# First normalisation's mean and variance moved from VectorE to two accumulating ScalarE passes; product banks awaited one by one; last two weight chunks issued ahead of the first transposes

## What was changed

Three things. Each tile of the first normalisation gets `sum_rows` (ScalarE copy with an accumulated row sum), `minus_mean` (VectorE, one column), a ScalarE square with an accumulated row sum, and then the centring as before; its VectorE statistics go. A group or small bank that served the weight product is awaited by `product_room` alone, not with all 14 parts. SyncE issues weight chunks 22 and 23 before the transposes of tiles 0 and 1. With these come some moves in the order of the queues: `latents(1)` ahead of product 7 in block 0, `score_bias` ahead of `add_product(n, 7)`, `minus_mean(t + 5)` and `sum_rows(t + 5)` at the end of a block.

```diff
+        rsum = sb("rsum", 8, F32)
+        rsqr = sb("rsqr", 8, F32)
...
             def group_room(k):
                 if k >= 2:
                     pe.wait_ge(v_group, k - 1)
                 else:
-                    pe.wait_ge(a_mh, 14)
-                    pe.wait_ge(v_ml, 14)
+                    product_room(1, k)
             def small_room(u):
                 k = SMALL[u]
                 if k < 2:
-                    pe.wait_ge(a_mh, 14)
-                    pe.wait_ge(v_ml, 14)
+                    product_room(1, 2 + k)
                     return ub[k % 2]
...
# TensorE, the loop over blocks
-                behind(n, 7)
                 if n == 0:
                     latents(1)
-                    behind(0, 3)
+                behind(n, 7)
                 if n < LAST:
                     norms(n + 1)
                     scores(n + 1, 0)
-                if n:
-                    behind(n, 3)
+                behind(n, 3)
                 behind(n, 4)
...
# VectorE
+            def minus_mean(t):
+                s = t % 8
+                ve.wait_ge(a_su, t + 1)
+                ve.tensor_scalar_mul(nm[1][:, s:s + 1], rsum[:, s:s + 1],
+                                     -1.0 / C).then_inc(v_nm[1], 1)
             def low_centred(k, t):
+                if k == 1:
+                    ve.wait_ge(a_qs, t + 1)
+                    ve.tensor_scalar(ve_[1][:, s:s + 1], rsqr[:, s:s + 1], 4.0 / C, 4.0 * EPS,
+                                     ALU.mult, ALU.add).then_inc(v_ve[1], 1)
+                    ve.wait_ge(a_hi[1], t + 1)
+                    ve.scalar_tensor_tensor(st[:, o + C:o + 2 * C], xt(t), nm[1][:, s:s + 1],
+                                            st[:, o:o + C], ALU.add,
+                                            ALU.subtract).then_inc(v_lo[1], 1)
+                    return
...
             def first_norm(t):
-                statistics(1, t)
+                minus_mean(t)
                 low_centred(1, t)
...
                 if n:
                     add_product(n - 1, 4)
-                    if n < LAST:
-                        statistics(1, t + 3)
+                    if i == 0:
+                        low_centred(1, t + 3)
                 if i >= 1:
                     low_exponentials(n, 1)
                 if n:
                     statistics(3, t - 2)
-                    if n < LAST:
+                    if n < LAST and i:
                         low_centred(1, t + 3)
...
                 if n + 2 <= LAST:
-                    statistics(1, t + 4)
+                    minus_mean(t + 4)
                 add_product(n, 6)
...
                 add_product(n, 5)
-                if 1 <= n < LAST:
-                    score_bias(n + 1)
-                add_product(n, 7)
                 if n == 0:
                     join_latents(1)
                     low_latents(1)
-                    add_product(0, 3)
-                    score_bias(1)
+                if n < LAST:
+                    score_bias(n + 1)
+                add_product(n, 7)
                 if n < LAST:
                     low_exponentials(n + 1, 0)
-                if n:
-                    add_product(n, 3)
+                add_product(n, 3)
+                if n + 2 <= LAST:
+                    minus_mean(t + 5)
...
# ScalarE
+            def sum_rows(t):
+                s, o = t % 8, (t % 2) * 2 * C
+                ac.wait_ge(d_x[t % 6], 16 * (t // 6 + 1))
+                if t >= 2:
+                    ac.wait_ge(d_t[1][t % 2], 16 * (t // 2))
+                ac.activation(st1[:, o:o + C], xt(t), AF.Copy,
+                              accum_out=rsum[:, s:s + 1]).then_inc(a_su, 1)
             def high_centred(k, t):
                 ac.wait_ge(v_nm[k], t + 1)
-                if t >= 2:
+                if k == 1:
+                    ac.activation(st1[:, o:o + C], xt(t), AF.Square, bias=nm[1][:, s:s + 1],
+                                  accum_out=rsqr[:, s:s + 1]).then_inc(a_qs, 1)
+                    ac.wait_ge(a_qs, t + 1)
+                elif t >= 2:
                     ac.wait_ge(d_t[k][t % 2], 16 * (t // 2))
...
                 if n + 2 <= LAST:
+                    sum_rows(t + 4)
                     high_centred(1, t + 4)
                 if n < LAST:
                     move_latents(n + 1)
                     high_latents(n + 1)
                     exponentials(n + 1, 0)
+                if n + 2 <= LAST:
+                    sum_rows(t + 5)
...
# SyncE
-            for q in range(12, 22):
+            for q in range(12, 24):
                 weights(q)
             transpose(1, 0)
             transpose(1, 1)
-            weights(22)
-            weights(23)
```

More of the change, by code:

```diff
@@ L147, in build_program @@
         rz = sb("rz", 2, F32)
-        bst = {k: sb(f"bst{k}", 12, F32) for k in (1, 2, 3)}
-        mv = {k: sb(f"mv{k}", 16, F32) for k in (1, 2, 3)}
+        rsum = sb("rsum", 8, F32)
+        rsqr = sb("rsqr", 8, F32)
+        bst = {k: sb(f"bst{k}", 12, F32) for k in (2, 3)}
+        mv = {k: sb(f"mv{k}", 16, F32) for k in (2, 3)}
         ve_ = {k: sb(f"ve{k}", 8, F32) for k in (1, 2, 3)}
@@ L181, in build_program @@
         v_group = sem("group_added")
-        v_bn = {k: sem(f"half_statistics{k}_made") for k in (1, 2, 3)}
-        v_mv = {k: sem(f"mean_variance{k}_made") for k in (1, 2, 3)}
+        v_bn = {k: sem(f"half_statistics{k}_made") for k in (2, 3)}
+        v_mv = {k: sem(f"mean_variance{k}_made") for k in (2, 3)}
         v_ve = {k: sem(f"variance{k}_scaled") for k in (1, 2, 3)}
@@ L200, in build_program @@
         v_rz = sem("reciprocals_made")
+        a_su = sem("rows_summed")
+        a_qs = sem("rows_squares_summed")
         a_wf = sem("first_halves_high_made")
@@ L311, in product, with product_room @@
                     done.then_inc(p_prod, 1)
+            def product_room(m, j):
+                if j == 0:
+                    pe.wait_ge(a_mh, 7 * m + 1)
+                    pe.wait_ge(v_ml, 7 * m + 1)
+                elif j == 1:
+                    pe.wait_ge(a_cb, m + 1)
+                elif j == 2:
+                    pe.wait_ge(a_mh, 7 * m + 2)
+                    pe.wait_ge(v_ml, 7 * m + 2)
+                    pe.wait_ge(v_t, 4 * m + 4)
+                else:
+                    pe.wait_ge(a_mh, 7 * m + 3)
+                    pe.wait_ge(v_ml, 7 * m + 3)
+                    pe.wait_ge(v_t, 4 * m + 3)
             def group_room(k):
@@ L475, in _ @@
                         product(a, c, False, c == NCH - 1)
[L477 to L491, removed]
             for a in range(8, 12):
@@ L563, in statistics @@
                 s = t % 8
-                if k == 1:
-                    ve.wait_ge(d_x[t % 6], 16 * (t // 6 + 1))
-                elif k == 2:
+                if k == 2:
                     ve.wait_ge(v_group, GROUP[("f1", t, 1)] + 1)
@@ L1065, in _ @@
                 if m == 1:
+                    sum_rows(0)
                     high_centred(1, 0)
+                    sum_rows(1)
                     high_centred(1, 1)
@@ L1077, in _ @@
             high_keys(1)
+            sum_rows(2)
             high_centred(1, 2)
+            sum_rows(3)
             high_centred(1, 3)
```

## The program it belongs to

```python
def _layernorm(x, axis=-1, eps=1e-5):
    m = jnp.mean(x, axis=axis, keepdims=True)
    v = jnp.var(x, axis=axis, keepdims=True)
    return (x - m) / jnp.sqrt(v + eps)

def ffn(x, weight):
    return jnp.einsum('bsi,oi->bso', x, jnp.sign(weight))

def attn(h, W_basis, W_v, b_v, W_o, b_o):        # B, T, C, R = 32, 2048, 1024, 64
    latent = h @ W_basis.T
    v = (h @ W_v.T + b_v).reshape(B, T, nh, hd).transpose(0, 2, 1, 3)
    scores = jnp.einsum('bqr,bkr->bqk', latent, latent) * (1.0 / math.sqrt(R))
    att = jax.nn.softmax(where(causal, scores, -inf), axis=-1)
    y = jnp.einsum('bqk,bhkd->bhqd', att, v).transpose(0, 2, 1, 3).reshape(B, T, C)
    return y @ W_o.T + b_o

x = x + 0.5 * ffn(_layernorm(x), weight)
x = x + attn(_layernorm(x), W_basis, W_v, b_v, W_o, b_o)
x = x + 0.5 * ffn(_layernorm(x), weight)
```

## The kernel as it stood

| | before |
|---|---|
| median of 3 runs | 2441.75 us (2441.45 to 2442.81) |
| the profiled execution | 2440.97 us |
| its span, slowest core | 2439.4 us (cores 2435.0 to 2439.4) |
| TensorE busy (matmul) | 2408.5 us, 99% |
| VectorE busy | 1461.8 us, 60% |
| ScalarE busy | 625.5 us, 26% |
| GpSimd busy | 503.5 us, 21% |
| share of TensorE in the chain that ended last | 94% |
| L571 VectorE statistics of 512 columns, all three normalisations | x384, 680 ns each, 245.6 us |
| L948 ScalarE centring of 1024 columns | x128, 1146 ns each |
| L585 VectorE low part of 1024 columns | x128, 1305 ns each |
| L367, L369, L371 `behind`, 512 columns | 379, 379, 380 ns each |

### Profiler output for the unedited kernel

One profiled execution on the slowest core, in us unless ns is written; L12 is line 12 of the kernel. 1 busy time (PEld: TensorE's weight loads), 2 busy tenths in 40 slices (PEclk: granted clock), 3 DMA queues, 4 the chain that ended last, 5 costly groups with the idle time before them and its releaser, 6 DMA issues.

```text
span 2439.4 us, 43343 instructions; the slowest of 8 cores (2435.0 to 2439.4 us)
## 1 busy us (share of the span) xinstructions
PE 2408.5 (99%) x15388; PEld 1473.0 (60%) x15388; DVE 1461.8 (60%) x2462; ACT 625.5 (26%) x926; POOL 503.5 (21%) x465
## 2 busy tenths in 40 slices
PE   9889999999999999999999999999999999999999
PEld 4445556765745566557755555676575556665774
DVE  6676665565477655654557766555547765565544
ACT  4332222221222222222212222222222222221221
POOL 0022212121212122212212221212112221221220
PEclk9999999999999999999999999999999999999999
DMA  6414333242144434331324433324214433432121
GB/s 214 102 30 93 81 87 70 44 87 61 27 105 89 85 70 87 78 70 27 87 61 89 94 85 81 71 43 87 61 27 108 99 72 69 87 85 64 29 51 52
DMA packets 423076, 183.56 MB, mean 75 GB/s; under 512 B 403025, under 2 KB 403153, under 8 KB 422866
## 3 DMA queue, kind: packets, MB, share of 16 engines
q1 hardware_dynamic: 421536, 180.39, 33.3%
q10 hardware_dynamic: 1330, 0.40, 0.1%
HBM read 46.54 MB, written 33.55 MB: 33 GB/s over the span
## 4 chain that ended last, share of the span: by engine, by line
PE 94%; DVE 2%; issue 1%; DMA 1%; ACT 1%; SPq 0%; DVEq 0%; POOL 0%; ACTq 0%; POOLq 0%
PE gb L350 35%; PE zb L434 10%; PE zb L439 10%; PE zb L437 10%; PE gb L367 8%; PE gb L371 8%; PE gb L369 8%; PE ub L382 2%; PE ub L407 1%; PE ub L406 1%; DMA t<-st 1%; PE zb L307 1%; DVE bst L571 1%; PE zb L308 1%; PE zb L309 1%
## 5 line engine op out<-in xcount | busy, mean ns | idle before, releaser
L350 PE MATMUL gb<-sgn,t 128*128 128x512 fp8e4 x4096 | 893.5, 380 | 11.2 <-DVE ml L719 6.7
L350 PEld LDWEIGHTS gb<-sgn,t 128*128 128x128 bf16 x4096 | 399.6, 98 | 490.4 <-issue 18.4
L434 PE MATMUL zb<-ph,hst 128*128 128x256 bf16 (+1 forms) x2304 | 603.6, 267 | 4.8 <-DVE pl L711 3.0
L437 PE MATMUL zb<-pl,hst 128*128 128x256 bf16 (+1 forms) x2304 | 603.5, 267 | 0.0
L439 PE MATMUL zb<-ph,hst 128*128 128x256 bf16 (+1 forms) x2304 | 601.9, 267 | 0.0
L1137 POOL TENSOR_TENSOR rs<-ve,mhalf 128x1 f32<-128x1 f32 x192 | 140.5, 732 | 1085.7 <-DVE ve L578 1084.4
L367 PE MATMUL gb<-mh,zh 128*128 128x512 bf16 x896 | 340.0, 379 | 6.0 <-DVE zl L644 3.8
L371 PE MATMUL gb<-mh,zl 128*128 128x512 bf16 x896 | 340.0, 380 | 0.0
L369 PE MATMUL gb<-ml,zh 128*128 128x512 bf16 x896 | 340.0, 379 | 0.0
L636 DVE SCALAR_TENSOR_TENSOR x_sb<-gb,rz,x_sb 128x512 f32<-128x512 f32 x256 | 188.6, 747 | 157.6 <-PE gb L371 114.1
L621 DVE SCALAR_TENSOR_TENSOR x_sb<-gb,rs,x_sb 128x512 f32<-128x512 f32 x256 | 191.1, 747 | 118.8 <-PE gb L350 117.8
(11 more groups left out here) (141 smaller groups left out, 1891.3 us busy)
## 6 DMA issues: line engine op xcount, KB each, us to landing
x_sb<-x_in SPq DMA_DIRECT2D x64, 512.0 KB, 3.8
y_out<-x_sb SPq DMA_DIRECT2D x64, 512.0 KB, 3.5
x_sb<-wo_t SPq DMA_DIRECT2D x5, 512.0 KB, 7.8
x_sb<-wv_n SPq DMA_DIRECT2D x5, 512.0 KB, 8.6
st<-w_t SPq DMA_DIRECT2D x4, 512.0 KB, 6.4
x_sb<-w_t SPq DMA_DIRECT2D x4, 512.0 KB, 6.0
t<-st SPq DMA_TRANSPOSE x128, 4.4
st<-wo_t SPq DMA_DIRECT2D x2, 512.0 KB, 10.7
```

Of the source, the lines that this page charges most:

```text
L350: done = pe.matmul(gb[k % 2][:, :], chunk(buf, t, c, low), sgn[:, c * C + h * 512:c * C + (h + 1) * 512], start=(low == 0 and c == 0), sto ...
L434: pe.matmul(out, keys(2 * j + kt, 0, c), ph[:, cols], start=(first and c % 4 < 2), stop=False, skip_group_check=True)
L437: pe.matmul(out, keys(2 * j + kt, 0, c), pl[:, cols], start=False, stop=False, skip_group_check=True)
```

## On the chip

The kernel needs nearly the same time, 0.42% less.

| | before | after |
|---|---|---|
| median of all runs beside each other | 2442.35 us | 2432.27 us |
| ratio, with its 95% interval | | 0.9958 (0.9945 to 0.9971) |
| the profiled execution | 2440.97 us | 2432.27 us |
| its span, slowest core | 2439.4 us | 2430.7 us |

The account below looks back on a forecast made before the run. TensorE was taken to bound the kernel, at full clock practically without gaps, so only early waits could be won. Terms 5.9 + 1 + 1.1 + 3.0 - 1.5 = 9.5 us gave 2432.3 us, range 2427.5 to 2439.5.

Parts of the forecast that it names:

- TensorE is full between 300 and 2300 us: Steady blocks: TensorE is busy 1997.89 of 2000 us, so gains lie only in waits of the first 180 us.
- f1 of tile 0 starts near 75.8 us: Prologue: with both causes of the 6.7 us wait gone, last sign chunk ready near 75.8 us, about 1.1 us wait left.
- the lower clock behind the long wait: First 48 matmuls of f1: 13.26 us against 10.4 us; shorter idle time should avoid some 2.9 us at lower clock.
- 5.9 us are kept: Prologue: of 8.5 us, 5.9 us stay, as the fourth group needs VectorE's addition, which moves only 5.9 us earlier.
- About 1 us more from tiles 2 and 3: Prologue: about 1 us gained where VectorE no longer sums tiles 2 and 3.
- 1.1 us at the end of block 0: End of block 0: VectorE's tile 4 statistics delay an addition TensorE awaits; 1.1 us of the 1.4 us wait saved.
- 3.0 us because the latents come one product earlier: End of block 0: the 3.0 us wait for the exponentials' low part should vanish, as latents come one product earlier.
- 1 to 2 us of new waits in the steady blocks: Steady blocks: ScalarE's two more passes on 64 tiles, 147 us, allowed 1 to 2 us of new waits.
- the rival: Square ahead of third pair's exponentials delays TensorE a whole pass in 30 blocks: 34 us, 2466 us; slower end, chance 0.08.

## Looking back

### Why the prediction was right, and which of its terms were not

The kernel came out at 2432.27 us where 2432.3 was forecast. The main cause is two moves in the order of queues, and not the ScalarE sums. Call prologue the time from the end of the weight product's third quarter to the first attention, and block 0 the time from there to f1 in block 1. The last two weight chunks ahead of the first transposes, alone, took the prologue from 60.90 to 57.70 us on the slowest cores and from 60.1 to 56.7 by the medians of all eight (2437.89 us beside 2441.19). The new order at the end of block 0 (latents of block 1 ahead of product 7, norms and scores ahead of product 3), added to the chunks and the split bank waits, took block 0 from 49.73 to 44.54 us, and the time from 2436.89 to 2432.32 us. Everything but the ScalarE sums has the ratio 0.9956; the whole change has 0.9958. The sums are worth 0.4 us in the prologue (57.41 to 57.04 us) and nothing further on.

- *TensorE is full between 300 and 2300 us, and only waits of the first 180 us can be won.* Right. Behind block 0 the two kernels differ by 0.2 us in 2254.
- *f1 of tile 0 starts near 75.8 us, with about 1.1 us of wait left, and the lower clock behind the long wait goes.* Right: 75.99 us, 1.19 us, and 32 matmuls in 7.07 us.
- *Of that, 5.9 us are kept, because the fourth group of f1 needs VectorE's addition.* (f1 of tiles 0 and 1 is four groups of 16 matmuls in two banks, and an addition of VectorE frees a bank.) Mis-sized: 3.8 us were kept (the work behind f1 began at 98.34 us before and at 94.53 after). The bound was seen, and the addition came 0.4 us later than I put it (88.51 us, not 88.1). What I left out is that the new wait of 2.41 us ahead of the fourth group can bring the clock down as the old one did: on the slowest core, and on 3 of 8 in all, 16 matmuls then take 5.30 us, not 3.61. With that addition moved forward the wait and the slow stretch both went, and the kernel took 2428.42 us (2442.56 us for the kernel before, run beside it). The Trainium skill, "TensorE: Matmul & The Clock Gate", section "What's actually happening", says that the low clock is the default and that activity is what releases it. The trace agrees: 0.67 of full speed on the mean right behind an idle TensorE, 1.00 ahead of it and 1.00 over all of f1 once the idle time is gone.
- *About 1 us more from tiles 2 and 3.* Missed, it is 0: between the end of f1 and the first attention both kernels took 37.31 us (98.34 to 135.65, 94.53 to 131.84). VectorE was ready earlier, but its next operation waits 2.92 us (1.46 before) for the norms, which TensorE multiplies only behind the fourth quarter of the weight product. A saving on VectorE was put into the sum without asking what TensorE held back from it.
- *1.1 us at the end of block 0 because VectorE's statistics no longer stand ahead of an addition.* Near in size (the wait of 1.4 us went whole) and too narrow in cause. With the new order and the statistics left on VectorE, that wait goes too; with the old order and ScalarE sums it goes as well. Either is enough, so the sums are worth 1.5 us in block 0 with the old order (49.73 to 48.23 us; two cores of eight gained only 0.3) and nothing with the new one (44.54 and 44.67 us).
- *3.0 us because the latents come one product earlier.* Right in cause, too small in size. With the old order put back the wait returned at 3.02 us, and behind it 5.3 us at 0.70 of full speed. Left out on the other side was what the new order costs: the latents now wait up to 1.0 us for their transposed tile. Block 0 as a whole gave 5.1 us, not the 4.1 of both terms. The wait itself comes of one slow operation: VectorE's low part took 2.9 us on nearly every core, and on the three cores of 40 with the old order where it took 0.69 us the wait was 0.83 us and the clock held. With the ScalarE sums, the old order and the quick low part, block 0 took 44.55 us, as short as with the new order, so, by that one core, what the new order gains beside those sums is that it hides the slow low part.
- *1 to 2 us of new waits in the steady blocks from ScalarE's 147 us.* They are not there. ScalarE's busy time rose by 146.5 us; TensorE's waits behind block 0 changed in kind, from 1.8 us for transposes to additions of VectorE, and not in sum. The sum is 4.1 us in both kernels, with no wait for the exponentials in it. So the rival, a square's length lost in every block, is not borne out.

So the total was met by errors of both signs, which is luck: against the 9.5 us of the sum, 2.1 too much in f1 and 1 too much for tiles 2 and 3, 1 too little in block 0 and 1.5 allowed for waits that did not come, which makes 8.9 us; the spans say 8.7, the medians 10.1. The part of the sum about VectorE's bound and the part about the clock were each seen, but not put together: the clock was priced for the wait that went and not for the one that came, nor for the 3.0 us wait in block 0.

### What to carry to other kernels

Where TensorE is the bound, price each wait with the clock that follows it, the waits that a change makes as well as those it removes: on the slowest cores a start brought forward 2.0 us was worth 0.3 us here, and one addition moved forward in another queue was worth 3.9 us (1.0 and 2.2 us on the cores where the clock held). Look at every core before a stretch of lower clock is counted: the same wait had one behind it on 18 cores of 32. Giving ScalarE 146 us more to relieve VectorE, both off the path, gave 0.4 us beyond what the order of the queues gave by itself, so look first at what stands in a queue ahead of the operation that is awaited: a load behind a transpose, a product ahead of the latents. And when the last wait of a stage is removed by two parts of a change at once, only leaving out each of them in turn tells which one counts.

### What the runs showed of the hardware that I had not expected

The clock fell behind an idle time as short as 2.41 us, on 18 cores of the 32 that had it, where I had taken only the 6.69 us wait of the kernel before to bring it down. What a fall does is seen behind the 3.65 us wait in block 0 of the kernel after: matmuls of 512 columns start 0.43 us apart while the clock is down and 0.22 us apart when it is back (151.54 and 151.97 us, 154.64 and 154.86 us). The Trainium skill, "TensorE: Matmul & The Clock Gate", section "Wait — 56ns, not 53.3ns?", gives 426.7 and 215.7 ns for these; the trace agrees.

Each accumulating pass of ScalarE comes with a second instruction. Timeline of the kernel after:

```profile
57.95 1.04 ACT L956 ACTIVATE st<-x_sb 128x1024 bf16<-128x1024 f32 x1
58.89 0.19 ACT L956 ACTIVATION_READ_ACCUMULATOR st<-x_sb 128x1 f32 x1
59.43 1.15 ACT L964 ACTIVATE st<-x_sb,nm 128x1024 bf16<-128x1024 f32 x1 [0.35 <-DVE nm L583]
60.49 0.19 ACT L964 ACTIVATION_READ_ACCUMULATOR st<-x_sb,nm 128x1 f32 x1
```

The sum and the square take 1.04 and 1.15 us, and 0.19 us each to read the sum out.

The low part at the root of the 3.0 us wait is slow by itself. In the kernel after:

```profile
163.83 2.90 DVE L725 TENSOR_TENSOR pl<-e_sb,ph 128x512 bf16<-128x512 f32 x1 [0.35 <-ACT ph L1046]
```

```profile
163.83 5.12 POOL L1206 TENSOR_TENSOR x_sb<-x_sb,bp 128x1024 f32<-128x1024 f32 x2
```

It takes 2.90 us where the mean of its 144 is 0.96 us, and starts together with GpSimd's two bias additions; before, it took 2.88 us, also starting with them. The Trainium skill, "GPSIMD Engine Reference", section "1. Specifications", says that GpSimd shares its ports to the on-chip memory with VectorE and contends with VectorE operations that have two inputs there. The overlap agrees with that. No run here moved the additions away, but the cores differ. In the five kernels with the old order of block 0, 37 cores of 40 have a low part of 2.88 or 2.89 us and a TensorE wait of 3.02 to 3.06 us for it. On three it took 0.69 us, although the additions began at the same moment, to within 0.01 us. Core 2 of the kernel with only the weight chunks moved:

```profile
165.69 0.69 DVE L711 TENSOR_TENSOR pl<-e_sb,ph 128x512 bf16<-128x512 f32 x1 [1.71 <-ACT ph L1021]
165.69 2.91 POOL L1174 TENSOR_TENSOR x_sb<-x_sb,bp 128x1024 f32<-128x1024 f32 x1
166.95 0.27 PE L434 MATMUL zb<-ph,hst 128*128 128x256 bf16 x1 [0.83 <-DVE pl L711]
```

The wait is 0.83 us, the clock stays at 1.00 behind it, and block 0 takes 46.36 us instead of 49.74. So the 2.2 us by which the low part is slow make the long wait; that GpSimd's additions are what slows it remains an inference, and why it is spared on three cores is open.
